# Paired sums of squares, a pool of PSUM banks, a split second layer and rotation on TensorE in a transformer block kernel

### What does this kernel compute?

```python
# x: (2, 2048, 128) float32; one head; everything below in float32 unless cast
def attn(h):                                  # h = layernorm(x)
    q = rope((h @ Wq.T).astype(bf16)); k = rope((h @ Wk.T).astype(bf16))
    # rope(v) = v * cos + concat(-v[64:], v[:64]) * sin
    s = q @ k.T / sqrt(128)
    o = where(causal, exp(s), 0).sum(-1)      # one number per row
    return relu(o * fc1_w + fc1_b) @ fc2_w.T + fc2_b   # 16 inner, 128 out
def ffn(h):                                   # constant logits: in effect expert 1 alone
    return relu(h @ W1[1] + b1[1]) @ W2[1] + b2[1]     # 128 -> 256 -> 128
x = x + layernorm(attn(layernorm(x)))
x = x + layernorm(ffn(layernorm(x)))
```

### What was edited?

- Sums of squares: one `bn_stats` instruction now reads two tiles interleaved column by column, so that its even and odd halves are the two tiles; the `bn_aggr` steps are gone, and the eps step scales by 1/128. Eps steps may run on ScalarE, sums and sine products on any of two engines.
- PSUM is eight banks of 512; each step names its bank or banks behind `#`, and waits for the last user of each bank.
- fc2 with two banks is done as two matmuls, on rows 0 to 63 and 64 to 127, of 256 columns each.
- Units 0 and 1 (the two half groups) get their swapped halves by `rot`, a matmul with a shifted identity, and the sine product reads PSUM; the others keep the transfers.
- The bias b2 is added by VectorE (`bias`) for units 0 to 3, and by the matmul that opens the bank for the other five.
- The table loads have other sizes, and the order of all steps is new. The `blank` steps hold 6 matmuls in place of 25.

```diff
-SEGMENT = 1024
-PER_SEG = SEGMENT // GROUP
+N_BANKS = 8
+PER_SEG = 2
...
+TABLES = [(0, 256), (256, 256), (512, 512), (1024, 512), (1536, 512)]
...
-mask.0 repeat.0 load_x.0 load_x.3 load_wqk.0 load_x.5 stat1.0 load_table.2 var1.0 load_x.4 eps1.0.P stat1.3 rstd1.0
-load_fc.0 blank.7 wqk.0 load_x.1 norm1.0.P var1.3 +wqk.0.A eps1.3.D load_x.8 stat1.5 rstd1.3 blank.2 tr1.0 load_x.6
...
+load_x.0 load_wqk.0 blank.5#7 load_x.1 repeat.0 mask.0 load_x.2 load_x.4 load_fc.0 stat1.0 eps1.0.D wqk.0#0 rstd1.0
+load_x.3 stat1.1 load_x.5 eps1.1.A norm1.0.D load_w1.0 rstd1.1 +wqk.0.A stat1.2 tr1.0#1 load_table.0 blank.1#7
+norm1.1.D +tr1.0.A load_x.6 stat1.4 eps1.2.A load_x.7 k.0#1 rstd1.2 load_table.1 stat1.3 load_w2.0 tr1.1#0 fc.0#2
...
     def free(self, engine, name, *unit):
-        before = self.users.index((name, unit)) - len(self.tensors)
-        if before >= 0:
-            who, n = self.users[before]
-            self.emptied[who].wait(engine, *n)
...
+        for b in self.of_step[name, unit]:
+            at = self.users[b].index((name, unit))
+            if at > 0:
+                before, n = self.users[b][at - 1]
+                if before in self.emptied:
+                    self.emptied[before].wait(engine, *n)
...
         def add_eps(eng, k, n):
...
-            eps[k].done(eng.tensor_scalar(ve[:, g, slot[k], t], mv[:, g, slot[k], t, 1], EPS, None, ALU.add), n)
...
+            eps[k].done(eng.tensor_scalar(ve[:, g, STAT_SLOT[k], t], squares(g, k, t), 1.0 / P, EPS, ALU.mult,
+                                          ALU.add), n)
...
+        def sin_product(eng, n, by_half):
...
+            if (n,) in by_swap:
+                eng.wait_ge(l_swap[n], 32)
+                sine.done(rope_product(eng, n, qk_swap, qk_swap, 1, by_half), n)
+            else:
+                made["rot"].wait(eng, n)
...
+                factor = table[:, 1, t0:t0 + w].unsqueeze(1).to_broadcast([P, 2, w])
+                sine.done(eng.tensor_tensor(qk_swap[:, g, :, c], source, factor, ALU.mult), n)
...
-                    for j in range(j0, j0 + tiles):
-                        ins = eng.bn_stats(stats[:, g, slot[k], j, :], (x_s if k == 1 else x1)[:, g, j, :])
...
-                    for j in range(j0, j0 + tiles):
-                        ins = eng.bn_aggr(mv[:, g, slot[k], j, :], stats[:, g, slot[k], j, :])
...
+                    for j in range(j0, j0 + tiles, 2):
+                        ins = eng.bn_stats(pair_stats(g, k, j), source[:, g, j:j + 2, :].rearrange("p t c -> p c t"))
+                    spread[k].done(ins, n)
...
+                elif name == "bias":
...
+                    biased.done(eng.tensor_tensor(bank, bank, b2_c[:, :].unsqueeze(1).to_broadcast([P, tiles, P]),
+                                                  ALU.add), n)
...
+                elif name == "rot":
...
+                    turned = ident_b[:, HALF:HALF + P]
+                    if len(own) == 1:
+                        mm = eng.matmul(psum[:, own[0], 0:2 * tiles * P].rearrange("p (i c) -> p i c", i=2), turned,
+                                        qk[:, g, :, c], start=True, stop=True)
...
                 elif name == "fc2":
...
-                    made[name].done(eng.matmul(nets.of(name, n)[:, 0:tiles, :], h1T[0:r, n, :], fc2[0:r, 0:tiles, :],
-                                               start=True, stop=True), n)
...
+                        for i in range(2):
+                            r = slice(PAIR * i, PAIR * (i + 1))
+                            mm = eng.matmul(psum[:, own[i], 0:2 * P], h1T[r, n, :],
+                                            fc2[r, 2 * i:2 * i + 2, :].rearrange("p j c -> p (j c)"), start=True, stop=True)
+                        made[name].done(mm, n)
...
+                    seeded = (n,) not in by_vector
+                    if seeded and b2_rows.place:
+                        b2_rows.wait(eng, 0)
+                        eng.matmul(bank[:, 0:tiles * P].rearrange("p (t c) -> p t c", c=P), ones_b[:, :],
+                                   b2_s[:, :].unsqueeze(1).to_broadcast([P, tiles, P]), start=True, stop=False)
```

More of the change, by code:

```diff
@@ L50 @@
[L50 to L69, removed]
@@ new lines @@
+rope.5.D hT.0#0 hT.2#1 +q.8.A scores.3.0.0#56 +k.8.D scores.4.3.1#2 +hT.0 q.7#3 sin.6.D exp.3.0.0 swap.8 rope.6.D
+exp.4.3.1 scores.4.1.1#0 scores.4.2.1#4 sum.3.D +hT.2 +q.7.D scores.5.1.1#5 scores.5.0.0#67 exp.4.2.1 cos.8.D
+scores.5.2.1#1 swap.7 exp.5.1.1 fc2.0#23 exp.5.0.0 sin.8.D scores.5.3.1#5 hT.3#4 stat3.0.D +hT.3 fc2.2#67 rope.8.D
+exp.5.3.1 eps3.0.D exp.4.1.1 stat3.2.D rstd3.0 scores.8.3.0#45 exp.5.2.1 exp.8.3.0 scores.8.3.1#01 eps3.2.P x1.0
+rstd3.2 exp.8.3.1 scores.5.3.0#45 stat4.0 fc2.3#23 exp.5.3.0 eps4.0.D scores.7.1.0#01 x1.2 rstd4.0 exp.7.1.0
@@ new lines @@
+hT.1#6 h0.5#0 +hT.1 sum.4.D scores.6.3.0#45 exp.6.0.1 +h0.5.D fc2.1#16 +h0.8.A stat4.7 scores.6.0.0#23 stat3.1.D
+eps4.7.A hT.4#7 h1.5#0 +hT.4 eps3.1.P exp.6.3.0 rstd3.1 y.2#7 +h1.5.D exp.6.0.0 b2split.0 x1.1 scores.6.1.1#45
+bias.2.D scores.6.1.0#23 exp.6.1.1 fc2.4#16 stat4.1 exp.6.1.0 rstd4.7 y.3#0 b2rows.0 stat3.4.D eps4.1.A sum.6.D
+eps3.4.A rstd3.4 hT.6#2 y.8#3 bias.3.D +hT.6 rstd4.1 stat5.3.A x1.4 fc2.6#24 y.0#5 stat3.6.D norm4.1.P stat4.4
+eps3.6.A stat5.8.A rstd3.6 stat5.2.A trz.1#1 y.5#6 norm4.7.P x1.6 eps4.4.A eps5.3.A rstd4.4 +trz.1.A stat4.6 eps5.8.A
@@ new lines @@
+rstd5.8 trz.7#1 stat5.5.D h0.1#2 rstd5.3 +trz.7.D h1.1#4 out.8 +h0.1.A eps5.5.D norm4.4.D h0.7#1 +h1.1.A h1.7#2
+eps4.6.D bias.0.D rstd4.6 trz.4#3 y.1#4 +trz.4.D norm4.6.P stat5.0.D +h1.7.D eps5.0.P trz.6#3 out.3 rstd5.0 h1.4#2
++trz.6.A bias.1.D h0.4#0 +h1.4.A out.0 eps5.2.A h0.6#3 +h0.4.A rstd5.2 stat5.1.D h1.6#5 eps5.1.D +h0.6.D rstd5.5 y.4#0
++h1.6.A out.2 rstd5.1 +h0.7.A out.5 y.6#7 stat5.4.D store.5 store.2 out.1 eps5.4.P store.3 rstd5.4 store.8 y.7#6
+store.0 stat5.6.D eps5.6.D out.4 stat5.7.A rstd5.6 eps5.7.A store.4 rstd5.7 out.6 store.1 out.7 store.6 store.7
@@ L78, in read_steps @@
     for word in STEPS.split():
+        word, _, banks = word.partition("#")
         name, *numbers = word.split(".")
         who = LETTER[numbers.pop()] if numbers[-1] in LETTER else None
-        order.append((name, tuple(int(v) for v in numbers), who))
+        order.append((name, tuple(int(v) for v in numbers), who, tuple(int(b) for b in banks)))
     return order
@@ L104, in __init__ @@
         self.sems, self.place, counts = {}, {}, {}
-        for step, unit, who in order:
+        for step, unit, who, _ in order:
             if step == name:
@@ L129, with __init__ @@
 class Banks:
[L132 to L133 removed]
+    def __init__(self, order, emptied):
+        self.of_step, self.users, self.emptied = {}, {}, emptied
+        for name, unit, _, banks in order:
+            if banks:
+                self.of_step[name, unit] = banks
+                for b in banks:
+                    self.users.setdefault(b, []).append((name, unit))
     def of(self, name, *unit):
[L136 removed]
+        return self.of_step[name, unit]
     def free(self, engine, name, *unit):
[L139 to L146 removed]
+        for b in self.of_step[name, unit]:
[4 more added lines that the diff above has]
+                    self.emptied[before].wait(engine, *n)
 def build(nc, x, tables, wqk_t, fc1_wb, fc2_wb, w1, b1, w2, b2, out):
@@ L231, in build @@
         cosine, sine, roped = signal("cos", "dve"), signal("sin", "dve"), signal("rope", "dve")
-        exps, summed = signal("exp", "act"), signal("sum", "dve")
+        exps, summed, biased = signal("exp", "act"), signal("sum", "dve"), signal("bias", "dve")
         x1_done, out_done = signal("x1", "dve"), signal("out", "dve")
         mean_fc, mean_w2, w2_done = signal("fcmean", "act"), signal("w2mean", "act"), signal("w2", "act")
-        mean_b2, b2_mid, b2_split, b2_done = (signal(n, w) for n, w in [("b2mean", "act"), ("b2", "act"),
-                                                                       ("b2split", "pool"), ("b2rows", "dve")])
-        slot = {1: 0, 3: 1, 4: 2, 5: 3}
-        on_pe = [(name, unit) for name, unit, who in order]
-        rings = Banks(ring, [u for u in on_pe if u[0] in ("tr1", "q", "k", "hT", "trz", "h0", "h1")], taken)
-        nets = Banks(net, [u for u in on_pe if u[0] in ("fc2", "y", "wqk", "w1", "fc")],
-                     {"fc2": x1_done, "y": out_done, "wqk": taken["wqk"], "w1": taken["w1"], "fc": taken["fc"]})
-        scores = Banks(score, [u for u in on_pe if u[0] == "scores"], {"scores": exps})
+        mean_b2, b2_done = signal("b2mean", "act"), signal("b2", "act")
+        b2_split, b2_rows = signal("b2split", "pool"), signal("b2rows", "dve")
+        banks = Banks(order, {**taken, "rot": sine, "scores": exps, "fc2": x1_done, "y": out_done})
+        by_swap = {unit for name, unit, _, _ in order if name == "swap"}
+        by_vector = {unit for name, unit, _, _ in order if name == "bias"}
         front_of = {(g, j): n for n, (g, j0, tiles) in enumerate(FRONTS) for j in range(j0, j0 + tiles)}
```

(137 more changed lines are left out.)

303 lines of the change are left out of this document (145 added, 158 removed).

### What did one profiled run look like?

How to read it: one execution, slowest core, us unless ns; L and a number is a source line. 1 busy time by engine, 2 the same in 40 slices (tenths; PEclk the granted TensorE clock), 3 DMA queues, 4 the chain that set the end, 5 groups by cost and what they waited for, 6 DMA issues and landing times.

```text
span 103.8 us, 1702 instructions
## 1 busy us (share of the span) xinstructions
PE 90.8 (87%) x445; PEld 51.8 (50%) x445; DVE 83.0 (80%) x347; ACT 75.0 (72%) x211; POOL 70.7 (68%) x99
## 2 busy tenths in 40 slices
PE   5996699499795997999999999999999979998920
PEld 2345244165324543534548545846746943596810
DVE  4668989686999999999299999984999574967731
ACT  4024977067864899999999899999999777704630
POOL 7596879999999864088992399084069772585360
PEclk9999999999999999999999999999999999999996
DMA  2899479023440000400400007003003004100333
GB/s 62 259 289 281 127 203 279 23 60 92 104 104 0 6 0 0 101 0 3 97 4 6 0 1 201 0 0 101 0 0 102 11 0 147 55 0 0 98 104 101
DMA packets 12019, 7.85 MB, mean 76 GB/s; under 512 B 854, under 2 KB 11114, under 8 KB 12010
## 3 DMA queue, kind: packets, MB, share of 16 engines
q1 hardware_dynamic: 12010, 7.75, 27.0%
HBM read 3.55 MB, written 2.10 MB: 54 GB/s over the span
## 4 chain that ended last, share of the span: by engine, by line
PE 60%; DVE 11%; ACT 10%; DMA 8%; SPq 4%; issue 3%; POOL 1%; POOLq 1%; DVEq 0%
PE ring L606 22%; PE net L652 13%; PE score L620 12%; PE net L638 6%; ACT score L447 5%; DMA fc_f<-fc_wb 4%; PE ring L598 4%; DMA qk_swap<-qk 4%; DVE qk_swap L316 3%; DVE qk_r L316 3%; DVE qk_r L332 2%; DVE qk L404 2%; SPq L262 2%; PE net L646 2%; ACT cols_n L404 2%
## 5 line engine op out<-in xcount | busy, mean ns | idle before, releaser
L394 POOL TENSOR_TENSOR rstd<-ve,half_neg 128x4 f32<-128x4 f32 (+1 forms) x36 | 35.7, 993 | 9.6 <-DVE ve L297 8.2
L447 ACT ACTIVATE score<-score 128x1024 f32<-128x1024 f32 (+7 forms) x48 | 36.9, 770 | 2.7 <-PE score L625 2.6
L620 PE MATMUL score<-qk_r 128*128 128x512 bf16 (+3 forms) x80 | 21.1, 347 | 1.6 <-ACT score L447 0.8
L297 POOL TENSOR_SCALAR ve<-mv 128x4 f32<-128x4 f32 (+1 forms) x20 | 6.7, 333 | 19.0 <-DVE mv L531 7.5
L606 PE MATMUL ring<-cols_n,wqk 128*128 128x512 f32 (+1 forms) x36 | 17.2, 571 | 1.3 <-ACT cols_n L404 0.8
L606 PE MATMUL ring<-cols_n,w_c 128*128 128x512 f32 (+1 forms) x36 | 16.8, 566 | 0.4 <-ACT cols_n L404 0.3
L652 PEld LDWEIGHTS net<-w_c,hid 128*128 128x128 f32 x128 | 15.5, 192 | 1.1 <-issue 0.7
L652 PE MATMUL net<-w_c,hid 128*128 128x128 f32 x128 | 15.7, 275 | 0.0
L620 PEld LDWEIGHTS score<-qk_r 128*128 128x128 bf16 x80 | 7.4, 98 | 14.7 <-ACT score L447 7.0
L404 ACT ACTIVATE cols_n<-ring 128x512 f32<-128x512 f32 (+1 forms) x14 | 7.5, 546 | 8.4 <-PE ring L598 8.4
L524 DVE BATCH_NORM_STATS2 stats<-net 128x6 f32<-128x128 f32 x40 | 8.8, 282 | 3.7 <-PE net L638 2.0
(11 more groups left out here) (75 smaller groups left out, 137.9 us busy)
## 6 DMA issues: line engine op xcount, KB each, us to landing
x_s<-x SPq DMA_DIRECT2D x7, 256.0 KB, 4.4
qk_swap<-qk SPq DMA_DIRECT2D x14, 128.0 KB, 2.4
out<-x_s SPq DMA_DIRECT2D x7, 256.0 KB, 2.3
table<-tables SPq DMA_DIRECT2D x4, 256.0 KB, 4.3
x_s<-x SPq DMA_DIRECT2D x2, 128.0 KB, 3.1
qk_swap<-qk SPq DMA_DIRECT2D x4, 64.0 KB, 2.2
w_f<-w SPq DMA_DIRECT2D x2, 128.0 KB, 2.3
out<-x_s SPq DMA_DIRECT2D x2, 128.0 KB, 1.8
```

Source lines behind the costliest of these rows:

```text
L394: ready[k].done(eng.tensor_tensor(rstd[:, g, slot[k], t], ve[:, g, slot[k], t], half_neg[:, 0:tiles], ALU.pow), n)
L447: exps.done(eng.activation(bank[:, 0:width], bank[:, 0:width], ACT.Exp, scale=scale_qk, accum_out=sums[:, g, s, j:j + 1]), n, j, s)
L620: mm = eng.matmul(bank[:, at:at + width], query, qk_r[:, g0 + c, 1, 0:width], start=True, stop=c < gb)
```

### How fast was the old version?

| | |
|---|---|
| Time, median of two runs | 105.88 us (105.56 to 106.2) |
| Profiled execution: its time / its span | 105.6 us / 103.8 us |
| TensorE busy | 90.8 us (87%) |
| VectorE busy | 83.0 us (80%) |
| ScalarE busy | 75.0 us (72%) |
| GpSimd busy | 70.7 us (68%) |
| TensorE busy, 20 to 30 / 30 to 40 / 40 to 50 us | 8.58 / 8.63 / 9.05 us |
| TensorE busy, 50 to 80 us | 30.0 us of 30 |
| TensorE busy, 96 to 104 us | 3.14 us |
| Mean granted TensorE clock | 0.99 |
| Bytes moved by transfers | 7.85 MB |

### What was expected?

TensorE work was taken to bound about 50 to 80 us, and chains through other engines the time before and the last 8 us. Sum: 105.9 - 4 - 2 - 1.5 = 98.4 us; forecast 98.5, range 94.5 to 102.5.

### Did it help?

Faster: a run takes 8.2% less time than it did.

The changed kernel takes 99.34 us, median of eleven runs from 96.81 to 101.63, against 105.97 us for the kernel before (ten runs, 105.41 to 106.59). The ratio is 0.918, 95% interval 0.9123 to 0.9237. It is formed from the fastest runs of each kernel alone, those within 1.5% of its fastest one, which of the changed kernel are only three (96.81 to 97.98 us), and so it stands for about 97.3 us. The ratio of the medians of all runs is 0.937. The profiled execution took 99.81 us, its span is 98.0 us.

The account below looks back on a forecast made before the run.

Parts of the forecast that it names:

- 4 us for the head: Before about 50 us: 3 us off for the swap transfer and 1 us for the fc steps.
- 2 us for TensorE's work: TensorE-bound stage, about 50 to 80 us: split fc2 and fewer bias matmuls, less added rotation passes, net about 2 us.
- 1.5 us for VectorE's: From 20 to 50 us: less VectorE work, mainly statistics and aggregates, shortens what feeds TensorE, another 1.5 us.
- 3 us for the removed transfer: Head, units 0 and 1: swapped halves from a matmul instead of the 3.90 us swap transfer, 3 us off.
- 1 us for the small first layer's steps: Head: the fc steps on ScalarE come later in the order, 1 us off.
- Two half-row passes in place of one: TensorE-bound stage: 14 fc2 passes, 7.3 us; side-by-side halves save at most about 3 us, nothing if in turn.
- four bias matmuls: TensorE-bound stage: four go, 1.5 us at most, and return as VectorE adds.
- The way to the other side: Head: fewer fillers halve TensorE's clock, 10 us of work takes 20, about 108 us; chance of slower 0.06.

### Why the prediction came out right, and which steps did not

The forecast was 98.5 us with a range of 94.5 to 102.5, faster; 99.34 us was measured, ratio 0.918. Direction and size are right, and the size is in part luck. The sum under it had terms of 4 us for the head, 2 us for TensorE's work and 1.5 us for VectorE's. Of the 8.7 us measured by the ratio, the rotation brought 2.8 us of the first term and the split fc2 with the bias adds 1.8 us of the second (nothing by the medians), while order and pairing together, of which the sum held only VectorE's 1.5 us, brought 4.1 us.

**The main cause is the paired statistics and the new order with its free banks together; neither does it alone.** With everything else as before, times by ratio to 105.97 us:

| | single statistics | paired statistics |
|---|---|---|
| old order, rings of two | 106.0 us | 105.3 us (0.9937) |
| new order, pool of banks | 108.8 us (1.027) | 101.8 us (0.9611) |
| the same, with rotation, split fc2, bias adds | 108.7 us (1.0261) | 97.3 us (0.918) |

Pairing brings 0.7 us in the old order, 7.0 us in the new one and 11.4 us in the complete kernel. The order costs 2.8 us with single statistics and gains 3.5 us with paired ones. The two together bring 4.1 of the 8.7 us; the rotation (2.8 us) and the split fc2 with the bias adds (1.8 us) bring the rest, and without pairing nothing (1.027 against 1.0261). By the medians of all runs the shares are 4.5 us for order and pairing, 2.4 us for the rotation and nothing for the split and the bias adds (101.36 us against 100.97 without them), of 6.6 us in all. The first two hold either way; that the third is worth anything is not shown.

The mechanism: in the old order the steps, not VectorE, set when TensorE gets work. Pairing alone took VectorE from 83.0 to 73.3 us and left TensorE's stages as they were, with 10.2 us of work left at 88 us against 10.9. The new order with the pairing lets TensorE run ahead: at the full-rate lengths, about 9.6 us of real passes begun in the first 20 us instead of 7.5 (an estimate; the busy times, 15.3 and 9.6 us, hold a longer stretch at half rate after), 2.5 us more from 20 to 50 us, and 3.4 us instead of 10.9 left at 88 us. The new order without the pairing leaves 13.0 us there, with the pairing but without the rotation, the split and the bias adds 4.9. From 20 to 50 us the new kernel fills ScalarE, 29.3 of 30 us against 24.4 before (27.0 in the new order with nothing else changed), so there the fullest engine is ScalarE, and no run tried to relieve it. To feed TensorE, VectorE takes on work (the cosine products and rope sums of GpSimd, statistics of 116 tiles instead of 104, more hidden-layer evictions, bias adds) and stands at 80.1 of 98.0 us. With single statistics it needs 93.3 us, TensorE is busy only 27.1 of 30 us from 50 to 80 us, and the kernel is slower than before. The table shows the interaction; that VectorE's load carries it is read from these stages.

**The step that failed was the one on VectorE, which priced its shorter busy time as a term by itself.** It saw rightly that all 104 aggregates go (9.7 us) and set the worth at 1.5 us. Alone, in the old order, it is 0.7 us; in the new order it is the difference between a kernel 8% faster and one 3% slower. And the busy time it forecast to fall by some 8 us net fell by 2.9: the freed time was spent.

**The new order had no term of its own.** The prediction named waits it would shorten, not the reordering. No run parts the order from the pool of banks; in the list, five y results (y.2, y.3, y.8, y.0, y.5) already stand in banks before the first `out` step, so two net banks in turn would not carry this order. That is read from the list and wasn't tried.

**The rotation was sized well, by a reason that was half of it.** The forecast was 3 us for the removed transfer, as a link of the chain; with the transfer put back for units 0 and 1 the ratio is 0.944, 2.8 us more. What it cost there was VectorE's queue: VectorE stood idle 4.11 us for the transfer, and TensorE 2.85 us for a normalization that waited behind the sine product. The 1 us for the small first layer's steps, which were to come later, has no support: their load stands in the chain after as well, 4.16 us long, and so do their four steps on ScalarE, 1.4 us as before.

**The TensorE term was mis-sized.** Two half-row passes in place of one were allowed about 3 us if they ran side by side, and four bias matmuls 1.5 us. In the chain of waits a full fc2 went from 0.86 us to 0.63, so seven of them save 1.6 us; by busy time it is 4.9 us against 7.3. The half-row passes overlap in part. A bias matmul holds 0.21 us of the chain, so four are 0.8 us, not 1.5. The Trainium skill (TensorEngine Tiling (Array Packing), "When to Use Tiling") gives a contraction of 64 as the case for two tiles of rows at once; the trace here gives 1.37 times, for four float32 instructions of 256 columns in place of two of 512. What the split and the bias adds are worth together is the step from 0.9611 (0.9532 to 0.9691) to 0.944 (0.9383 to 0.9496), 1.8 us by the ratio and nothing by the medians; net 2 us was forecast, with the rotation passes counted in.

**The way to the other side did occur, for far less work than it was priced at.** Fewer fillers were to let TensorE run at half rate in the head, with 10 us of real work taking 20. The granted clock reads 1.00 there in both kernels, yet a float32 product of 256 columns takes 1.22 us in the profile after until about 13 us, and 0.70 us in the profile before from 7 us on. These are the lengths of the 1.2 and the 2.4 GHz level: fillers of 512 columns follow each other every 0.42 us at the start of both profiles, and every 0.22 us from 10.24 us on in the one before, and 512 columns over these times are 1.2 and 2.4 GHz. With the same six fillers the lengths stayed long until about 13 us in the run without the three TensorE changes too, but were short from 5 us on in the run that had only the two transfers back, whose list of steps is the same up to that point; with four fillers more they were short from 5 us on and the ratio was 0.917, as without. The Trainium skill (TensorE: Matmul & The Clock Gate, "What's actually happening") says the start of the full rate varies from run to run; these profiles agree. What TensorE did at half rate in the profiled execution was about 3.7 us of work by its full-rate lengths (an estimate, from the passes up to about 13 us), not 10, so it lost about that much there. How much of this reached the end isn't known.

**What is left open:** the part of the order and the part of the banks in the new order's share; how much of the fall of the granted clock (0.94 from 20 to 50 us with single statistics in the new order) is in the 11.4 us, and the spread of the changed kernel, 4.8 us over eleven runs against 1.2. Two of its sources are visible, the moment of the full rate and the length of the swap transfer (2.35, 3.83 and 4.31 us in three profiles at the same place), but they were not separated.

### What carries over to other kernels?

Here work taken from an engine that wasn't the limit was worth almost nothing until the order of steps spent it, and an order that leaned on that engine was only as good as the time freed there. So test both together and each alone before giving either the credit. A term for "less busy time" in a sum needs the question which wait ends sooner by it. Before comparing an engine's busy time in two profiles, check that the same shape takes the same time in both: here it made a lead of some 2 us look like 5.7 us. And where steps are taken strictly in order, the price of a late transfer is not its own consumer's but that of all that stands behind it in that engine's list.

### What did the hardware show that was not expected?

GpSimd slows VectorE's products with two inputs. A bfloat16 product of 1024 columns takes 0.66 us on VectorE while GpSimd has at most a small tile and 1.52 to 1.65 us beside GpSimd's elementwise work. With GpSimd's steps moved away the same two products took 0.69 us each. Giving VectorE seven such steps, 15.5 us of GpSimd, left VectorE's busy time at 82.2 us from 83.0 and made the old kernel 1.7% faster by the ratio (0.9755 to 0.9897), 1.0% by the medians, with no other change. The Trainium skill (SBUF — State Buffer, "SBUF: two separate sides") says that a VectorE instruction with two inputs in SBUF and a GpSimd one that reads SBUF take a shared port in turn, each holding it for a whole instruction; these lengths agree.

The granted clock column reads 1.00 in the profile after over the first 13 us, in which a float32 product of 256 columns takes 1.22 us against 0.70 us later. The length of a known shape is the safer reading.
